# A ninth table picked on TensorE, transposes moved next to their block's products, and layers moved to later blocks

## The chip, the cores and the metric

The kernel runs on one core of a Trainium2 chip. The metric is the device time of one launch, in microseconds (us); lower is better.

## The reference

The kernel computes a recommendation tower for 512 samples. Each sample has a dense vector x of 128 numbers and 26 ids; id f selects a row of 128 numbers in table f. One table has 125,000 rows, eight have 12,500, eleven have 1,250 and six have 1,000.

```python
e = stack([tbl_f[ids[:, f]] for f in range(26)], axis=1)     # 512 x 26 x 128
sd = einsum('bfd,bd->bf', e, x)                              # 26 dots with x
pairs = einsum('bfd,bgd->bfg', e, e)[:, iu, ju]              # 325 pairs f < g
h = concatenate([x, sd, pairs, x], axis=1)                   # 512 x 607
h = maximum(h @ W_top1 + b_top1, 0)                          # 512
h = maximum(h @ W_top2 + b_top2, 0)                          # 256
y = h @ W_top3                                               # 1
```

Everything is float32.

## The kernel before

**Layout.** For each sample the kernel wants 27 vectors (x and 26 embeddings) as columns of `vecs`, 128 numbers down the partitions, 32 places per sample. There are two ways to bring an embedding there.

**Picked tables.** For the `HOT` tables (eight: six of 1,000 rows, two of 1,250) the whole table is loaded and rows are selected by matrix products (`pick`). SP loads a table in two DMAs (`load_table`), ScalarE rounds it to its high part (`round_table`), VectorE subtracts to get the low part. TensorE spreads the ids of a table over the partitions (`spread_ids`). VectorE makes one one-hot matrix of 125 x 512 for each eighth or tenth of the table (line 560), ScalarE makes the last two or three of them in two steps each (lines 700 and 708). TensorE multiplies each with the high and the low part (line 358). ScalarE copies the result to `vecs` (`place_pick`, line 684). A table of 1,250 rows has ten one-hots: seven on VectorE, three on ScalarE.

**Gathered tables.** For the other (`COLD`) tables GpSimd issues indirect DMAs, each of which gathers 128 rows into one of 19 ring places (`rows`, line 329). One gather holds 16 tables of 8 samples, or the remaining tables of as many samples as fit (`SPAN`). With 18 cold tables two remain, so a span has 64 samples, one gather of the remaining tables and 8 wide ones: 9 gathers for two blocks, 72 in all. TensorE transposes gathers in groups (`transposes(j)`, of `TG_SIZES[j]` gathers, line 384) into one of two PSUM banks, the even groups into the one and the odd groups into the other. VectorE copies the even groups to `vecs` (line 585), ScalarE the odd ones (line 689). `transposes(j)` waits until group j - 2 has been copied. GpSimd waits for the ring: gather g needs the transpose of gather g - 19.

**Blocks.** The 512 samples are 16 blocks of 32 (4 blocks are a tile). `gram(b)` (line 400) makes the products of all vectors of a block in 32 small matrix products into one of four PSUM banks. VectorE and ScalarE each read two of the four sample groups into `staging` (`read_block`, lines 620 and 744), which has two halves, used by tiles in turn. When a tile is read, SP folds the staging half into `dots` by ten DMAs (`fold`, line 259); `read_block(8)` and `read_block(12)` wait for the folds of tiles 0 and 1, and the fold of tile 2 waits until layer 1 of tile 0 has been done, since `dots` has two halves too. Blocks 14 and 15 go to `dots` by matrix products instead (`move`, line 420).

**Layers.** `layer_1_dense(t)` and `layer_1(t)` (lines 431 and 438) multiply 32 and 48 pieces of W_top1; `read_h1` (lines 600 and 728) is the bias and the maximum. `layer_2(t)` (line 450) needs h1, `layer_3(t)` (line 471) needs h2, and `layer_1_dense(t)` waits until y of the tile before has been read (`s_y_done`).

**Order.** All orders are written out by hand and each engine runs its own list in order. After pick i the groups `TG_DONE[i-1]` to `TG_DONE[i] - 1` are transposed; VectorE and ScalarE copy the groups of pick i - 2 in their iteration i, ScalarE behind `place_pick(i - 1)` and `round_table(i + 1)`. After the picks the blocks run; ahead of the products of block b the groups up to those of block b + 1 are transposed, one block ahead. `tg_of(b)` is the last group that block b needs. `LAYER_1`, `LAYER_2` and `LAYER_3` say behind which block the layers of tiles 0 and 1 stand.

The functions that the change touches:

Of the kernel before, what the change touches and what calls it, by code (L numbers as in the profile page):

```python
# [18 lines left out]

SLOTS = FIELDS + 1  # L20
PITCH = 32
HOT = [5, 6, 7, 16, 19, 24, 2, 3]
HOT_ROWS = [1000] * 6 + [1250] * 2
NHOT = len(HOT)
KP = 125
KTS = [r // KP for r in HOT_ROWS]
# [11 lines left out]
BLOCKS = BATCH // BLOCK  # L38
# [29 lines left out]
TGS = len(TG_SIZES)  # L68
TG_FIRST = [sum(TG_SIZES[:j]) for j in range(TGS)]

TG_DONE = [1, 2, 3, 4, 5, 7, 8, 9]


KS_ACT = [[6, 7] if k == 8 else [7, 8, 9] for k in KTS]
# [16 lines left out]
LAST = TILES - 1  # L91
BY_DMA = 2 * BLOCK

LAYER_1 = {9: 0, 12: 1}
LAYER_2 = {10: 0, 13: 1}
LAYER_3 = {11: 0}

FIRST_GROUPS = GROUPS - P // WIDE // QUADS

# [13 lines left out]
def tg_of(block):  # L113

    return TGS - 1 if block == BLOCKS - 1 else TG_SPAN * (block // SPAN_BLOCKS) + 1 + block % SPAN_BLOCKS
# [7 lines left out]
def build(nc, ins, out):  # L123
    with ExitStack() as ctx:
# [210 lines left out]
        def _(pe):  # L335
# [156 lines left out]
            done = TG_DONE[-1]  # L492
# [1 line left out]
            pe.wait_ge(s_pad_dve, 1)  # L494
            pe.wait_ge(s_pad_act, 1)
            for b in range(BLOCKS - 2):
                while done <= tg_of(min(b + 1, BLOCKS - 3)):
                    transposes(done)
                    done += 1
                gram(b, 0, GROUPS, tg_of(b))  # L500
                if b in LAYER_1:
                    if LAYER_1[b] == 0:
                        pe.wait_ge(s_w1, 16 * 5)
                        pe.wait_ge(s_fold, 1)
                    layer_1_dense(LAYER_1[b])
                    layer_1(LAYER_1[b])
                if b in LAYER_2:
                    if LAYER_2[b] == 0:
                        pe.wait_ge(s_w2, 16 * 3)
                    layer_2(LAYER_2[b])  # L510
                if b in LAYER_3:
                    layer_3(LAYER_3[b])

            b = BLOCKS - 2
            while done <= tg_of(b):
                transposes(done)
                done += 1
            layer_3(LAST - 2)
            gram(b, 0, GROUPS, TGS - 3)
            layer_1_dense(LAST - 1)  # L520
            layer_1(LAST - 1)
            transposes(TGS - 2)
            layer_2(LAST - 1)
            pe.wait_ge(s_select, 16)
            move(b)
            gram(b + 1, 0, FIRST_GROUPS, TGS - 2)
# [11 lines left out]
        def _(dve):  # L538
# [55 lines left out]
            done = TG_DONE[-1]  # L594
# [38 lines left out]
                nc.vector.tensor_copy(dots[:, LAST % 2, :, c0:c0 + BLOCK], moved()).then_inc(s_moved_read, 1)  # L633

            for b in range(BLOCKS - 2):
                while done <= tg_of(min(b + 1, BLOCKS - 3)):
                    place(done)
                    done += 1
                read_block(b)
                if b in LAYER_1:  # L640
                    read_h1(LAYER_1[b])
                if b in LAYER_2:
                    read_h2(LAYER_2[b])
                if b in LAYER_3:
                    read_y(LAYER_3[b])
            b = BLOCKS - 2
            while done <= tg_of(b):
                place(done)
                done += 1
            read_y(LAST - 2)  # L650
            read_block(b)
            read_h1(LAST - 1)
            place(TGS - 2)
            read_h2(LAST - 1)
            read_moved(b)
            read_block(b + 1)
            place(TGS - 1)
# [8 lines left out]
        def _(act):  # L666
# [85 lines left out]
                last.then_inc(s_diag_act, 1)  # L752

            for b in range(BLOCKS - 2):
                while done <= tg_of(min(b + 1, BLOCKS - 3)):
                    place(done)
                    done += 1
                read_block(b)
                if b in LAYER_1:
                    read_h1(LAYER_1[b])  # L760
                if b in LAYER_2:
                    read_h2(LAYER_2[b])
            b = BLOCKS - 2
            while done <= tg_of(b):
                place(done)
                done += 1
            read_block(b)
            read_h1(LAST - 1)
            place(TGS - 2)
            read_h2(LAST - 1)  # L770
            read_block(b + 1)
            place(TGS - 1)
            read_last_groups()
# [65 lines left out]
```

## Time and profile before

| | |
|---|---|
| three runs | 121.05, 121.2, 122.19 us, median 121.2 |
| profiled execution | 119.86 us, of which the span of the trace is 118.1 |
| TensorE products | 101.1 us busy, 86% of the span, 1070 instructions |
| TensorE weight loads | 79.7 us, 67% |
| VectorE | 71.2 us, 60% |
| ScalarE | 58.5 us, 50% |
| GpSimd | 73.7 us, 62% |
| granted clock, mean | 0.986 |

The profile is one execution. Times in it count from the start of the span. The difference between the profiled execution's time and its span, 1.8 us, lies around the traced instructions. Busy shares are means over stages: the picks fill roughly the first 56 us and the blocks and layers the rest. A timeline row merges neighbouring instructions of one kind, so the second number, the time it took, reaches a little into the next row; the distance of two starts is the better measure of a step's cost.

### The profile page before, as it was taken

What the parts mean: (1) busy time and instruction counts of PE and PEld (TensorE: products, weight loads), DVE (VectorE), ACT (ScalarE), POOL (GpSimd) and SP (SyncE); (2) the same over time, 40 slices, a digit from 0 to 9 for tenths busy, and PEclk for the clock granted to TensorE, in tenths of its full rate; (3) what the DMA queues carried; (4) which work ended last, traced back from release to release, by engine and by line L of the source; (5) the groups of instructions that cost most, each with busy time, mean ns of one, the idle gap of its engine ahead of it and who ended that gap; (6) DMA issues with size and microseconds to landing.
All of it is one profiled execution on the core that took longest, in us unless ns stands there. A gap on an engine that the chain in (4) does not pass through costs nothing.

```text
span 118.1 us, 2696 instructions
## 1 busy us (share of the span) xinstructions
PE 101.1 (86%) x1070; PEld 79.7 (67%) x1070; DVE 71.2 (60%) x131; ACT 58.5 (50%) x112; POOL 73.7 (62%) x81
## 2 busy tenths in 40 slices
PE   4999959999999989498899907998719999899892
PEld 4677625767556656286898806997519988797890
DVE  4599799999999999990586442224304254215021
ACT  5979581969877999502676430243402232313011
POOL 3777777777777776777777677677777770000000
PEclk9999999999999999999999998599999999999999
DMA  3998997394969311121213223221123221000000
GB/s 82 273 239 180 244 292 187 72 298 142 254 213 276 87 44 47 44 65 44 51 50 98 79 73 94 61 67 50 44 71 98 58 73 46 9 0 6 0 0 3
DMA packets 6654, 12.15 MB, mean 103 GB/s; under 512 B 2796, under 2 KB 3841, under 8 KB 6642
## 3 DMA queue, kind: packets, MB, share of 16 engines
q1 hardware_dynamic: 4322, 7.25, 23.3%
q0 software_dynamic: 2304, 4.72, 14.6%
q8 instruction: 8, 0.13, 0.4%
q14 instruction: 4, 0.03, 0.1%
q10 hardware_dynamic: 16, 0.02, 0.1%
HBM read 11.30 MB, written 0.00 MB: 96 GB/s over the span
## 4 chain that ended last, share of the span: by engine, by line
PE 48%; POOL 20%; DVE 14%; issue 10%; DMA 4%; POOLq 1%; ACT 0%; DVEq 0%
POOL rows L329 20%; PE ps_gram L358 13%; DVE one_hot L560 8%; PE ps_act L438 5%; PE ps_gram L400 5%; PE ps_dve L438 5%; DMA rows<-in_cold,gids 4%; PE ps_tp L384 3%; PE ps_tp L347 3%; DVE table_lo L569 3%; PE ps_act L431 3%; PE ps_gram L342 2%; PE ps_dve L450 2%; PE ps_dve L431 2%; PE ps_tp L462 2%
## 5 line engine op out<-in xcount | busy, mean ns | idle before, releaser
L329 POOL DMA_INDIRECT rows<-in_cold,gids x72 | 72.0, 1000 | 21.9 <-issue 20.1
L560 DVE TENSOR_SCALAR one_hot<-ps_gram,row_id 125x512 fp32r<-125x512 f32 x51 | 34.3, 740 | 1.5 <-PE ps_act L342 1.5
L358 PE MATMUL ps_gram<-one_hot,table_hi 125*128 125x512 f32 x68 | 29.0, 446 | 1.5 <-DVE one_hot L560 1.5
L358 PE MATMUL ps_gram<-one_hot,table_lo 125*128 125x512 f32 x68 | 26.7, 412 | 0.0
L384 PE MATMUL ps_tp<-ident,rows 128*128 128x128 f32 x72 | 12.3, 284 | 9.5 <-DMA rows<-in_cold,gids 7.2
L744 ACT COPY staging<-ps_gram 27x208 f32<-27x208 f32 (+1 forms) x32 | 10.4, 324 | 19.5 <-PE ps_gram L400 17.3
L620 DVE COPY staging<-ps_gram 27x208 f32<-27x208 f32 (+1 forms) x32 | 11.5, 361 | 12.0 <-PE ps_gram L400 10.3
L358 PEld LDWEIGHTS ps_gram<-one_hot,table_hi 125*128 125x128 f32 x68 | 13.0, 201 | 8.6 <-DVE one_hot L560 6.6
L400 PE MATMUL ps_gram<-vecs 128*59 128x52 f32 x512 | 16.7, 219 | 1.2 <-ACT vecs L684 0.7
L400 PEld LDWEIGHTS ps_gram<-vecs 128*59 128x59 f32 x512 | 15.0, 134 | 3.6 <-issue 1.3
L384 PEld LDWEIGHTS ps_tp<-ident,rows 128*128 128x128 f32 x72 | 8.0, 140 | 13.2 <-DMA rows<-in_cold,gids 7.9
L684 ACT COPY vecs<-ps_gram 128x512 f32<-128x512 f32 x8 | 8.5, 1066 | 14.4 <-PE ps_gram L358 14.4
L358 PEld LDWEIGHTS ps_gram<-one_hot,table_lo 125*128 125x128 f32 x68 | 13.5, 200 | 2.7 <-DVE table_lo L569 0.4
L585 DVE COPY vecs<-ps_tp 128x512 f32<-128x512 f32 (+1 forms) x13 | 7.0, 536 | 9.6 <-PE ps_tp L384 9.5
L569 DVE TENSOR_TENSOR table_lo<-table,table_hi 125x1024 fp32r<-125x1024 f32 (+1 forms) x8 | 10.3, 1282 | 0.1
L600 DVE TENSOR_SCALAR h<-ps_dve,b 128x128 f32<-128x128 f32 x8 | 2.4, 346 | 12.8 <-PE ps_dve L438 12.8
L708 ACT ACTIVATE one_hot<-staging 125x512 fp32r<-125x512 f32 x17 | 9.7, 625 | 0.0
L680 ACT CAST table_hi<-table 125x1024 fp32r<-125x1024 f32 (+1 forms) x8 | 8.8, 1106 | 1.0 <-DMA table<-in_tbl 1.0
L689 ACT COPY vecs<-ps_tp 128x512 f32<-128x512 f32 (+2 forms) x12 | 6.0, 499 | 3.4 <-PE ps_tp L384 3.3
L728 ACT ACTIVATE h<-ps_act,b 128x128 f32<-128x128 f32 x8 | 2.5, 364 | 9.3 <-PE ps_act L438 9.3
L438 PE MATMUL ps_act<-dots,w_dots 128*128 128x128 f32 x48 | 6.7, 295 | 0.4 <-DVE dots L633 0.4
L438 PEld LDWEIGHTS ps_act<-dots,w_dots 128*128 128x128 f32 x48 | 6.4, 212 | 0.5 <-DVE dots L633 0.5
(55 smaller groups left out, 90.5 us busy)
## 6 DMA issues: line engine op xcount, KB each, us to landing
table<-in_tbl SPq DMA_DIRECT2D x6, 448.0 KB
rows<-in_cold,gids POOLq DMA_INDIRECT x72, 2.8
table<-in_tbl SPq DMA_DIRECT2D x2, 560.0 KB
w_dots<-in_w_dots SPq DMA_DIRECT2D x3, 256.0 KB
w_dense<-in_w_dense SPq DMA_DIRECT2D x1, 512.0 KB
w<-in_W_top SPq DMA_DIRECT2D x1, 512.0 KB
table<-in_tbl SPq DMA_DIRECT2D x6, 52.0 KB
dense<-in_r_dense_features SPq DMA_DIRECT2D x1, 256.0 KB, 6.3
```

Source lines behind the costliest of these rows:

```text
L329: pool.indirect_dma_start(out=rows[:, g % ROW_RING, :], out_offset=None, in_=ins["cold"], in_offset=bass.IndirectOffsetOnAxis(ap=gids[:, g ...
L358: return pe.matmul(ps_pick[:, i % 2, :], part[0:KP, i % HL_RING, k * D:(k + 1) * D], one_hot[0:KP, (hot_first(i) + k) % HOT_RING, :], star ...
L384: last = pe.transpose(ps_tp[j % 2][:, k * P:(k + 1) * P], rows[:, (TG_FIRST[j] + k) % ROW_RING, :], ident[:, :])
L400: last = pe.matmul(ps_gram[at:at + USED, b % GRAM_RING if bank is None else bank, g * COLS:(g + 1) * COLS], vecs[:, p0 * PITCH:p0 * PITCH ...
L438: last = pe.matmul(ps_h1[o], w1_dots[:, j, o * P:(o + 1) * P], dots[:, t % 2, j, :], start=False, stop=(j == BAND_STEPS - 1), skip_group_c ...
L560: nc.vector.tensor_scalar(one_hot[0:KP, c % HOT_RING, :], ps_ids_dve[i % 2][0:KP, :], row_id[kt][0:KP, k:k + 1], None, ALU.is_equal).then_ ...
L569: nc.vector.tensor_sub(table_lo[0:KP, i % HL_RING, 0:n], table[0:KP, i % RAW_RING, 0:n], table_hi[0:KP, i % HL_RING, 0:n].bitcast(F32)).th ...
L620: last = nc.vector.tensor_copy(dst, src)
L680: nc.scalar.copy(table_hi[0:KP, i % HL_RING, 0:n], table[0:KP, i % RAW_RING, 0:n]).then_inc(s_hi, 1)
L684: nc.scalar.copy(places[:, :, 1 + i], ps_pick[:, i % 2, :]).then_inc(s_pick_placed, 1)
L708: nc.scalar.activation(one_hot[0:KP, c % HOT_RING, :], distance[0:KP, n, :], ACT.Relu, bias=1.0, scale=-1.0).then_inc(s_hot_act, 1)
L744: last = nc.scalar.copy(dst, src)
```

## The change

- Table 8 (1,250 rows) becomes the ninth picked table; 17 tables are gathered. One table remains beside the 16 wide ones, so a span is 128 samples with one gather of the remaining table and 16 wide ones: 17 gathers for four blocks, 68 in all. The groups are [1, 4, 4, 4, 4] for each span, the last being [1, 4, 4, 4, 3, 1], 21 groups instead of 25. `tg_of(b)` becomes 5 (b // 4) + 1 + b % 4, except for block 15.
- `TG_DONE` has nine entries; groups 4 and 5 are transposed after pick 4, and the picks end with group 9 (34 gathers).
- Up to block 8 the transposes stay one block ahead (`AHEAD = 9`). Block 9 transposes nothing, and from block 10 on a block's groups are transposed directly in front of its products, with the copies by VectorE and ScalarE in the same order.
- Layer 1 of tile 0 moves from behind block 9 to behind block 11, layer 2 from behind block 10 to behind block 11, layer 3 from behind block 11 to behind block 12. Within a block's turn layer 3 now stands ahead of layer 1.
- At block 14, layer 3 of tile 1 and layer 1 of tile 2 move ahead of the block's transposes, and layer 2 of tile 2 moves ahead of the transposes of the group after it.

```diff
--- before.py
+++ after.py
@@ -19,8 +19,8 @@
 
 SLOTS = FIELDS + 1
 PITCH = 32
-HOT = [5, 6, 7, 16, 19, 24, 2, 3]
-HOT_ROWS = [1000] * 6 + [1250] * 2
+HOT = [5, 6, 7, 16, 19, 24, 2, 3, 8]
+HOT_ROWS = [1000] * 6 + [1250] * 3
 NHOT = len(HOT)
 KP = 125
 KTS = [r // KP for r in HOT_ROWS]
@@ -68,7 +68,7 @@
 TGS = len(TG_SIZES)
 TG_FIRST = [sum(TG_SIZES[:j]) for j in range(TGS)]
 
-TG_DONE = [1, 2, 3, 4, 5, 7, 8, 9]
+TG_DONE = [1, 2, 3, 4, 6, 7, 8, 9, 10]
 
 
 KS_ACT = [[6, 7] if k == 8 else [7, 8, 9] for k in KTS]
@@ -91,9 +91,11 @@
 LAST = TILES - 1
 BY_DMA = 2 * BLOCK
 
-LAYER_1 = {9: 0, 12: 1}
-LAYER_2 = {10: 0, 13: 1}
-LAYER_3 = {11: 0}
+AHEAD = 9
+
+LAYER_1 = {11: 0, 12: 1}
+LAYER_2 = {11: 0, 13: 1}
+LAYER_3 = {12: 0}
 
 FIRST_GROUPS = GROUPS - P // WIDE // QUADS
 
@@ -494,10 +496,12 @@
             pe.wait_ge(s_pad_dve, 1)
             pe.wait_ge(s_pad_act, 1)
             for b in range(BLOCKS - 2):
-                while done <= tg_of(min(b + 1, BLOCKS - 3)):
+                while done <= tg_of(b + 1 if b < AHEAD else b):
                     transposes(done)
                     done += 1
                 gram(b, 0, GROUPS, tg_of(b))
+                if b in LAYER_3:
+                    layer_3(LAYER_3[b])
                 if b in LAYER_1:
                     if LAYER_1[b] == 0:
                         pe.wait_ge(s_w1, 16 * 5)
@@ -508,19 +512,17 @@
                     if LAYER_2[b] == 0:
                         pe.wait_ge(s_w2, 16 * 3)
                     layer_2(LAYER_2[b])
-                if b in LAYER_3:
-                    layer_3(LAYER_3[b])
 
             b = BLOCKS - 2
+            layer_3(LAST - 2)
+            layer_1_dense(LAST - 1)
+            layer_1(LAST - 1)
             while done <= tg_of(b):
                 transposes(done)
                 done += 1
-            layer_3(LAST - 2)
             gram(b, 0, GROUPS, TGS - 3)
-            layer_1_dense(LAST - 1)
-            layer_1(LAST - 1)
+            layer_2(LAST - 1)
             transposes(TGS - 2)
-            layer_2(LAST - 1)
             pe.wait_ge(s_select, 16)
             move(b)
             gram(b + 1, 0, FIRST_GROUPS, TGS - 2)
@@ -633,25 +635,25 @@
                 nc.vector.tensor_copy(dots[:, LAST % 2, :, c0:c0 + BLOCK], moved()).then_inc(s_moved_read, 1)
 
             for b in range(BLOCKS - 2):
-                while done <= tg_of(min(b + 1, BLOCKS - 3)):
+                while done <= tg_of(b + 1 if b < AHEAD else b):
                     place(done)
                     done += 1
                 read_block(b)
+                if b in LAYER_3:
+                    read_y(LAYER_3[b])
                 if b in LAYER_1:
                     read_h1(LAYER_1[b])
                 if b in LAYER_2:
                     read_h2(LAYER_2[b])
-                if b in LAYER_3:
-                    read_y(LAYER_3[b])
             b = BLOCKS - 2
+            read_y(LAST - 2)
+            read_h1(LAST - 1)
             while done <= tg_of(b):
                 place(done)
                 done += 1
-            read_y(LAST - 2)
             read_block(b)
-            read_h1(LAST - 1)
+            read_h2(LAST - 1)
             place(TGS - 2)
-            read_h2(LAST - 1)
             read_moved(b)
             read_block(b + 1)
             place(TGS - 1)
@@ -752,7 +754,7 @@
                 last.then_inc(s_diag_act, 1)
 
             for b in range(BLOCKS - 2):
-                while done <= tg_of(min(b + 1, BLOCKS - 3)):
+                while done <= tg_of(b + 1 if b < AHEAD else b):
                     place(done)
                     done += 1
                 read_block(b)
@@ -761,13 +763,13 @@
                 if b in LAYER_2:
                     read_h2(LAYER_2[b])
             b = BLOCKS - 2
+            read_h1(LAST - 1)
             while done <= tg_of(b):
                 place(done)
                 done += 1
             read_block(b)
-            read_h1(LAST - 1)
+            read_h2(LAST - 1)
             place(TGS - 2)
-            read_h2(LAST - 1)
             read_block(b + 1)
             place(TGS - 1)
             read_last_groups()

```

## Rows read from the trace of the kernel before

**Rows 1.** waits: engine, line, what it waited for; us in total, times, longest.

```profile
POOL rows L329 <- issue: 20.1, 66, 0.3
...
PE ps_tp L384 <- DMA rows<-in_cold,gids: 7.2, 3, 3.5
```

**Rows 2.** timeline of GpSimd: start us, us, engine, line; gathers 38 and 71.

```profile
55.36 0.94 POOL L329 DMA_INDIRECT rows<-in_cold,gids  x1 [0.30 <-issue]
...
96.57 0.94 POOL L329 DMA_INDIRECT rows<-in_cold,gids  x1 [0.30 <-PE ps_tp L384]
```

**Rows 3.** the page's DMA issues: count and median us to landing.

```profile
rows<-in_cold,gids POOLq DMA_INDIRECT x72, 2.8
```

**Rows 4.** timeline of VectorE, picks 6 and 7 (one-hots, low part).

```profile
42.80 4.69 DVE L560 TENSOR_SCALAR one_hot<-ps_gram,row_id 125x512 fp32r<-125x512 f32 x7
47.41 1.48 DVE L569 TENSOR_TENSOR table_lo<-table,table_hi 125x1280 fp32r<-125x1280 f32 x1
...
49.01 3.38 DVE L560 TENSOR_SCALAR one_hot<-ps_gram,row_id 125x512 fp32r<-125x512 f32 x5
```

**Rows 5.** timeline of ScalarE between picks 4 and 6.

```profile
36.24 1.08 ACT L684 COPY vecs<-ps_gram 128x512 f32<-128x512 f32 x1 [1.54 <-PE ps_gram L358]
...
38.30 0.25 ACT L689 COPY vecs<-ps_tp 128x128 f32<-128x128 f32 x1
```

**Rows 6.** timeline of TensorE, last pick and first block products.

```profile
50.03 0.63 PE L384 MATMUL ps_tp<-ident,rows 128*128 128x128 f32 x4 [1.67 <-ACT vecs L689]
...
54.92 0.40 PE L358 MATMUL ps_gram<-one_hot,table_lo 125*128 125x512 f32 x1
...
56.46 4.54 PE L400 MATMUL ps_gram<-vecs 128*59 128x52 f32 x160 [0.70 <-ACT vecs L684]
```

**Rows 7.** timeline of the SP queue, the first fold's ten issues.

```profile
60.99 7.49 SPq L259 DMA_DIRECT2D dots<-staging  x10
```

**Rows 8.** timeline of ScalarE, first reading of block 8.

```profile
69.64 0.66 ACT L744 COPY staging<-ps_gram 27x208 f32<-27x208 f32 x2 [1.92 <-DMA dots<-staging]
```

**Rows 9.** timeline of TensorE, two transposes that waited for rows.

```profile
71.59 0.66 PE L384 MATMUL ps_tp<-ident,rows 128*128 128x128 f32 x4 [3.53 <-DMA rows<-in_cold,gids]
...
87.97 0.66 PE L384 MATMUL ps_tp<-ident,rows 128*128 128x128 f32 x4 [2.90 <-DMA rows<-in_cold,gids]
```

**Rows 10.** timeline of TensorE, layers, products, transposes, the move.

```profile
73.28 1.23 PE L431 MATMUL ps_act<-dense_t,w_dense 128*128 128x128 f32 x4
...
78.44 0.60 PE L384 MATMUL ps_tp<-ident,rows 128*128 128x128 f32 x4
...
84.47 0.60 PE L471 MATMUL ps_dve<-h,w 128*1 128x128 f32 x4
...
97.72 1.08 PE L400 MATMUL ps_gram<-vecs 128*59 128x52 f32 x32 [0.26 <-DVE vecs L585]
98.72 0.71 PE L431 MATMUL ps_act<-dense_t,w_dense 128*128 128x128 f32 x4
...
102.40 0.49 PE L384 MATMUL ps_tp<-ident,rows 128*128 128x128 f32 x3
103.35 1.13 PE L450 MATMUL ps_dve<-h,w 128*128 128x128 f32 x8 [0.46 <-DVE h L600]
...
105.31 0.69 PE L420 MATMUL ps_gram<-staging,select 27*32 27x32 f32 x54
105.94 0.86 PE L400 MATMUL ps_gram<-vecs 128*59 128x52 f32 x24
```

**Rows 11.** timeline of VectorE, reading of y, copy of four gathers.

```profile
85.36 0.28 DVE L610 COPY y<-ps_dve 1x128 f32<-1x128 f32 x1
...
96.97 0.69 DVE L585 COPY vecs<-ps_tp 128x512 f32<-128x512 f32 x1 [1.08 <-PE ps_tp L384]
```

**Rows 12.** by stretch: us, busy us (count) per engine, granted clock, DMA share, GB/s.

```profile
73.30:74.30 1.00, 1.00 (x7) 1.00 (x5) 0.41 (x2) 0.41 (x2) 0.70 (x2) 0.50 0.20 59
...
88.00:89.50 1.50, 1.50 (x36) 1.33 (x36) 0.69 (x1) 0.00 (x0) 1.20 (x2) 1.00 0.31 96
```


## The prediction

> **What bounds the kernel now.** I read the waits first, then each engine's timeline. GpSimd issues 72 gathers with only its own 0.30 us of issue between them [rows 1], one every 1.25 us ((96.57 - 55.36)/33, gathers 38 and 71, counted from 0, of [rows 2]), and rows are there 2.8 us after an issue [rows 3]. TensorE waits three times for rows, 7.2 us in all [rows 1], the longest until 71.59 and 87.97 us [rows 9]. That is the second half. In the first half VectorE makes one-hots without a gap until 52.4 us [rows 4]. From 88 us TensorE runs nearly without a pause to the end [rows 9, 10]: the last rows land near 97.51 + 2.8 = 100.3 us, and their transpose comes only after 105.94. So the chain is VectorE (picks), GpSimd (gathers) until 88 us, then TensorE.
>
> **Step 1, gathers.** 17 gathered tables make 4 spans of 17 gathers, 68 instead of 72. The last issue starts 4 x 1.25 = 5.0 us earlier, at 91.6. Block 10 needs gather 46 (start 55.36 + 8 x 1.25 = 65.4, rows there at 69.1), block 11 gather 50, block 12 gather 55 (80.3), block 13 gather 59 (85.3), block 14 gather 63 (90.3), block 15 gather 67 (95.3). The ring of 19 holds nobody up: gather 53 (start 74.1) needs the transpose of gather 34, which is at 68 us below, and gathers 58, 62 and 66 have 8 us and more.
>
> **Step 2, the ninth pick.** VectorE gains seven one-hots, 4.61 us (start 42.80 to 47.41), one low part, 1.40 (47.41 to 48.81), and copies four gathers instead of one after pick 5, +0.4: its last one-hot moves from 52.4 to 58.8 [rows 4]. Behind it stand the seventh pair and three more pairs of products, 8 x 0.235 us, so the last product ends at 60.6 instead of 55.15 (54.92 + 0.23), and the products of the blocks, 1.31 us behind, start at 61.9 instead of 56.46 [rows 6]: **+5.45**. A new wait lies inside: after pick 4 TensorE now transposes groups 4 and 5, and group 5 needs group 3 copied, which ScalarE does only behind the pick's own copy and the rounding of table 6 (36.24 to 38.30), and then with some 0.6 for four gathers (0.69 on VectorE, [rows 11]): 38.9 instead of 37.2 [rows 5]. It replaces the 1.67 us wait for ScalarE ahead of pick 7 [rows 6], since there the pair of odd groups is gone; VectorE is by then the later one again, so I cost it at 0 (bounds 0 and 1.7). ScalarE's three one-hots, its rounding and the copy of the pick (1.0 us) fit in its idle time ahead of 55.35; the table's 640 KB are issued at 38 us and used at 50: 0. Bounds of the step: 4.7 (ten pairs of products alone, 20 x 0.235) and 6.9.
>
> **Step 3, blocks 0 to 9.** 34 gathers are transposed before the blocks, so blocks 0 to 6 run at 0.9 us each, to 68.2. Then groups 10, 11 (0.7), block 7 (1.0), group 12 (0.6), blocks 8 and 9: the transposes of group 13 end at 73.0. 34 transposes stand here instead of 45, -1.65 at 0.15 each.
>
> **Step 4, a wait that nobody sees today.** Block 8 is the first that overwrites a staging half: its readers wait for the fold of tile 0. The fold starts 4.53 us after the blocks (60.99 against 56.46); SP spends 7.49 us on its ten issues, and the data are there at 69.64, 8.65 after the start [rows 6 to 8]. ScalarE lost 1.92 us to it, but beside TensorE's wait for rows. Now the rows come early and the fold late: start 66.4, landed 75.1. The copy of group 13 stands on ScalarE behind the readings of blocks 8 and 9. Before, the copy stood one block ahead; now it directly precedes block 10. So: 75.1 + 0.66 + 0.7 + 0.62 = 77.1 for block 10, where TensorE could have gone on at 73.6 with the copy alone: a stall of **4.1 us**, of which 3.5 are the fold's. The interval is SP's issue time, not bytes. The Trainium skill, "DMA: Bandwidth & Descriptors", section "Issuing engines are not separate DMA queues", says that the time the sequencer takes to start a DMA is usually small beside the DMA itself; the row disagrees (7.49 of 8.65 us), and by that rule, as an estimate, the fold would be in by 70 and the 3.5 us gone (rival B).
>
> **Step 5, from block 10 to the first part of block 15.** Start to start, from [rows 10, 11]: products of a block 1.0; both parts of layer 1 3.68 (98.72 to 102.40); layer 2 1.96; transposes 0.6, or 1.35 to the block's products when the copy is exposed (five gathers: 1.5); layer 1 to layer 2 with only the reading between 0.95; layer 3 to the next layer 1 1.2, because layer 1 waits for y to be read (84.47 to 85.64). Block 10 at 77.1; block 11's copy is behind VectorE's reading of block 10: 2.6, 79.7. Then 1.0 + 3.68 + 0.95 + 1.96 (layers 1, 2 of tile 0) = 87.3; 1.5 to block 12, 88.8; 1.0 + 1.2 + 3.68 = 94.7; 1.35 + 1.0 + 1.96 (block 13, layer 2) = 99.0; 0.5 for h2 + 0.95 + 3.68 = 104.1; 1.35 + 1.0 + 1.96 (block 14, layer 2) = 108.4; three transposes 0.45, the move 0.63: block 15 at 109.5 instead of 105.94, **+3.6**. Every row is there in time: nothing waits for a gather after 62 us. The layers of tile 0, placed for such waits, now fill none, and each exposed copy, reading of h1 and of y is paid. The tail is the same work. SP's second fold is issued by 81.4, the third starts when layer 1 of tile 0 has read its half (84.4) and lands at 93, needed at 100.5; the last lands at 106, needed at 114: 0.
>
> **Step 6, the clock.** After the 3.53 us wait the granted clock was 0.50, the 1.2 GHz level, for a stretch in which layer 1 of tile 0 stood; after 2.90 us it stayed at 1.00 [rows 9, 12]. A wait of 4.1 us is nearest to the first. That layer took 5.16 us (73.28 to 78.44) against 3.68 later (98.72 to 102.40) [rows 10]: 1.5 us lost. Here the slow stretch would hold two blocks' products and waits for copies; between 0 and 1.5 I take **0.9**. The Trainium skill, "TensorE: Matmul & The Clock Gate", section "HAM oscillation — how this bites in real kernels", says that long idle gaps between bursts of products put the clock back; this trace agrees.
>
> **Sum.** +3.6 + 0.9 = +4.5 on a profiled execution of 119.86 us (span 118.1): 124.4. The three timed runs have their median at 121.2, 1.3 higher, and no lower than 121.05; I put the difference on the median: 125.7.
>
> **Rivals.**
> A. *The same without the slow clock*: 121.2 + 3.6 = 124.8. For it: the 2.90 us wait cost nothing. Chance 0.25; the forecast has 0.50.
> B. *The fold does not hold block 10* (SP issues faster, or the readers get through): TensorE goes on at 73.6, no slow clock, +0.1: 121.3. Against it: the 1.92 us wait is in the trace. Chance 0.10.
> C. *Faster: TensorE's chain has slack.* Rows no longer wait (-7.2), 11 transposes fewer behind the picks (-1.65), +5.45 for the pick: -3.4, 117.8. The mechanism is that the hand-offs of step 5 lie beside other work as today. It decides if block 10 starts before 74 us and blocks 11 to 14 follow their transposes within 0.3 us. Against it, in the new order nothing stands between the transposes and their block. The Trainium skill, "Perfetto Trace Analysis", section "Identifying the Most-Contended Engine", calls the busy share of products a poor measure of distance from the bound; a TensorE that looks full may have room, which speaks for C. Chance 0.07.
> D. *Slower still*: the pick costs its upper bound (+1.45) and the slow clock comes twice or over layer 1 (+1.5): 128.6. Chance 0.08.
> E. *That layers sit where TensorE waits for rows* is true only if rows are late; then the last block would follow the gathers, 5.0 us earlier; this is C's side and inside its chance.
>
> **Numbers.** Likeliest 125.7, own range 124.3 to 127.2 (step 2 from 4.7, clock 0 to 1.5). The range 122.3 to 127.6 takes in A, half-sized folds and half-exposed copies; B, C and D lie outside, together 0.25 less what of B and D spreads in. A measurement of this kernel tells 1%, 1.2 us, from no change. Faster by over 1%: C, 0.07. Within 1%: B, 0.10. Slower: 0.83.
>
> **What would show it.** Block products start near 61.9 (step 2). No wait of TensorE for gathered rows after them, and the last gather at 91.6 (step 1). The transposes of group 13 done near 73, a wait of 4 us for ScalarE's copy, ScalarE itself waiting for the fold until 75 (step 4). Gaps of 0.7 to 0.9 us ahead of blocks 11 to 14 (step 5). Granted clock 0.50 in a stretch around 77 to 82 (step 6). The prediction is wrong if the picks end before 59 us, or if block 10 starts before 75.

## The result, and the profile after

The changed kernel takes 127.28 us (median of 4 runs, 126.42 to 127.7); the kernel before, with one more run, 121.12 (120.48 to 122.19). The ratio is 1.049, 95% interval 1.0395 to 1.0585: **slower by about 5%**. The profiled execution took 127.06 us, its span is 125.2 and its mean granted clock 0.959. Here and below the ratios use only those executions that lie within 1.5% of the fastest of their kernel, the medians use all of them, so a ratio can differ a little from the quotient of two medians.

The page of the changed kernel: busy time, share of the span and count by engine; then the granted clock in 40 slices of 3.13 us, in tenths; then, of the waits view, what TensorE, ScalarE and VectorE waited for around the blocks (us in total, times, longest).

```profile
PE 106.6 (85%) x1088; PEld 83.8 (67%) x1088; DVE 77.2 (62%) x137; ACT 63.3 (51%) x118; POOL 69.9 (56%) x77
...
PEclk9999999999999999999999995558999999999999
```

```profile
PE ps_gram L402 <- issue: 5.1, 2, 4.4
...
ACT staging L746 <- DMA dots<-staging: 4.8, 1, 4.8
...
DVE staging L622 <- DMA dots<-staging: 4.0, 1, 4.0
...
PE ps_gram L402 <- DVE vecs L587: 2.7, 4, 0.9
...
PE ps_tp L386 <- ACT vecs L691: 1.6, 1, 1.6
```

TensorE no longer waits for gathered rows at all (7.2 us before, [rows 1]). In their place stands one wait of 4.4 us of a block's products, put down to issue. Both readers name its cause: ScalarE and VectorE stood 4.8 and 4.0 us for the DMAs that fold `staging` into `dots`. Inside this wait, at 75.3 us, the clock falls, and it stays down for three slices and a part of a fourth.

The timelines of the changed kernel (start us, us, engine, line): TensorE from the last picks to the first part of block 15; ScalarE, the SP queue and the last gather of GpSimd.

```profile
61.93 6.28 PE L402 MATMUL ps_gram<-vecs 128*59 128x52 f32 x224 [0.67 <-ACT vecs L686]
...
72.67 0.66 PE L386 MATMUL ps_tp<-ident,rows 128*128 128x128 f32 x4
77.71 1.84 PE L402 MATMUL ps_gram<-vecs 128*59 128x52 f32 x32 [4.38 <-issue]
79.48 1.12 PE L386 MATMUL ps_tp<-ident,rows 128*128 128x128 f32 x4
81.39 1.85 PE L402 MATMUL ps_gram<-vecs 128*59 128x52 f32 x32 [0.78 <-DVE vecs L587]
83.17 1.22 PE L433 MATMUL ps_act<-dense_t,w_dense 128*128 128x128 f32 x4
...
88.92 1.13 PE L452 MATMUL ps_dve<-h,w 128*128 128x128 f32 x8 [0.79 <-DVE h L602]
...
92.27 1.07 PE L402 MATMUL ps_gram<-vecs 128*59 128x52 f32 x32 [0.78 <-DVE vecs L587]
...
94.50 0.71 PE L433 MATMUL ps_act<-dense_t,w_dense 128*128 128x128 f32 x4 [0.62 <-DVE y L612]
...
99.49 1.08 PE L402 MATMUL ps_gram<-vecs 128*59 128x52 f32 x32 [0.72 <-issue]
...
109.12 1.07 PE L402 MATMUL ps_gram<-vecs 128*59 128x52 f32 x32 [0.86 <-DVE vecs L587]
...
113.12 0.86 PE L402 MATMUL ps_gram<-vecs 128*59 128x52 f32 x24
```

```profile
75.65 1.35 ACT L746 COPY staging<-ps_gram 27x208 f32<-27x208 f32 x4 [4.83 <-DMA dots<-staging]
77.02 0.59 ACT L691 COPY vecs<-ps_tp 128x512 f32<-128x512 f32 x1
...
66.46 7.48 SPq L261 DMA_DIRECT2D dots<-staging  x10
...
91.63 0.94 POOL L331 DMA_INDIRECT rows<-in_cold,gids  x1 [0.30 <-PE ps_tp L386]
```

Read in order of time: TensorE is done with group 13's transposes at 73.3. ScalarE can only copy them at 77.02, behind its readings of blocks 8 and 9, which waited until 75.65 for the fold that SP began at 66.46. So block 10 starts at 77.71. Its 32 products, at the lower clock, then take 1.84 us instead of 1.07, and those of block 11 too. Blocks 11 to 14 each follow a gap of 0.7 to 0.9 us. The last gather is issued at 91.63, five us earlier than before [rows 2], and nobody waits for it.

The same by stretch (us, busy us and count of PE, PEld, DVE, ACT, POOL, granted clock, DMA share, GB/s):

```profile
61.90:73.00 11.10, 10.83 (x332) 10.27 (x333) 6.89 (x18) 6.23 (x18) 8.36 (x10) 1.00 0.28 72
73.00:77.70 4.70, 0.33 (x3) 0.11 (x2) 1.46 (x4) 1.89 (x5) 3.65 (x4) 0.74 0.29 75
77.70:85.40 7.70, 6.91 (x78) 6.32 (x79) 2.15 (x5) 1.30 (x4) 5.70 (x7) 0.50 0.27 70
...
88.90:113.10 24.20, 20.36 (x286) 18.39 (x287) 6.30 (x17) 5.60 (x16) 2.84 (x3) 1.00 0.09 25
```

From 77.7 to 85.4 the granted clock is 0.50, the 1.2 GHz level; the whole slow stretch runs from 75.3 to 85.5, 10.2 us, against 3.4 us in the kernel before (73.0 to 76.4, of which [rows 12] show a part). Three of the four executions have a mean clock of 0.959; the fourth, at 126.42 us, has 0.973, which would be some 6.7 us at 0.50 (an estimate: 0.027 of its span of 124.6 us, doubled).

### The profile page after: what moved, and what is told of

Its sections match the earlier page's. It is cut to its first block, busy times and chain, and to the rows that moved or that the text cites. A ratio compares the mean times of both kernels' runs of the same rounds, so it can differ in the third digit from the quotient of the medians.

```text
span 125.2 us, 2748 instructions
## 1 busy us (share of the span) xinstructions
PE 106.6 (85%) x1088; PEld 83.8 (67%) x1088; DVE 77.2 (62%) x137; ACT 63.3 (51%) x118; POOL 69.9 (56%) x77
## 4 chain that ended last, share of the span: by engine, by line
PE 79%; DVE 9%; issue 7%; ACT 3%; POOL 1%; POOLq 0%; ACTq 0%; DVEq 0%
PE ps_gram L360 32%; PE ps_gram L402 14%; PE ps_tp L386 6%; PE ps_act L440 5%; PE ps_dve L440 4%; PE ps_gram L344 3%; PE ps_dve L452 3%; PE ps_act L433 3%; DVE vecs L587 2%; PE ps_act L452 2%; PE ps_dve L433 2%; DVE staging L622 2%; PE ps_tp L464 1%; PE ps_tp L349 1%; DVE ones_row L542 1%
## 5 line engine op out<-in xcount | busy, mean ns | idle before, releaser
L331 POOL DMA_INDIRECT rows<-in_cold,gids x68 | 68.7, 1010 | 20.7 <-issue 18.9
L562 DVE TENSOR_SCALAR one_hot<-ps_gram,row_id 125x512 fp32r<-125x512 f32 x58 | 39.0, 742 | 1.5 <-PE ps_act L344 1.5
L360 PE MATMUL ps_gram<-one_hot,table_hi 125*128 125x512 f32 x78 | 32.7, 438 | 1.2 <-DVE one_hot L562 1.2
L360 PE MATMUL ps_gram<-one_hot,table_lo 125*128 125x512 f32 x78 | 30.0, 403 | 0.0
L402 PEld LDWEIGHTS ps_gram<-vecs 128*59 128x59 f32 x512 | 16.3, 144 | 10.7 <-issue 5.9
L360 PEld LDWEIGHTS ps_gram<-one_hot,table_hi 125*128 125x128 f32 x78 | 14.5, 195 | 9.4 <-DVE one_hot L562 7.1
L360 PEld LDWEIGHTS ps_gram<-one_hot,table_lo 125*128 125x128 f32 x78 | 15.1, 194 | 2.8
L571 DVE TENSOR_TENSOR table_lo<-table,table_hi 125x1024 fp32r<-125x1024 f32 (+1 forms) x9 | 11.7, 1304 | 0.0
L710 ACT ACTIVATE one_hot<-staging 125x512 fp32r<-125x512 f32 x20 | 11.3, 623 | 0.0
L702 ACT ACTIVATE staging<-ps_act,minus_row_id 125x512 f32<-125x512 f32 x11 | 6.8, 674 | 0.0
```

The source lines that it names most:

```text
L331: pool.indirect_dma_start(out=rows[:, g % ROW_RING, :], out_offset=None, in_=ins["cold"], in_offset=bass.IndirectOffsetOnAxis(ap=gids[:, g ...
L360: return pe.matmul(ps_pick[:, i % 2, :], part[0:KP, i % HL_RING, k * D:(k + 1) * D], one_hot[0:KP, (hot_first(i) + k) % HOT_RING, :], star ...
L402: last = pe.matmul(ps_gram[at:at + USED, b % GRAM_RING if bank is None else bank, g * COLS:(g + 1) * COLS], vecs[:, p0 * PITCH:p0 * PITCH ...
L562: nc.vector.tensor_scalar(one_hot[0:KP, c % HOT_RING, :], ps_ids_dve[i % 2][0:KP, :], row_id[kt][0:KP, k:k + 1], None, ALU.is_equal).then_ ...
L571: nc.vector.tensor_sub(table_lo[0:KP, i % HL_RING, 0:n], table[0:KP, i % RAW_RING, 0:n], table_hi[0:KP, i % HL_RING, 0:n].bitcast(F32)).th ...
L710: nc.scalar.activation(one_hot[0:KP, c % HOT_RING, :], distance[0:KP, n, :], ACT.Relu, bias=1.0, scale=-1.0).then_inc(s_hot_act, 1)
```

## The experiments

Ratios are against the kernel before, run on the same chip (its medians there: 121.86 us for e1 to e4, 121.35 for e5 to e8, 121.0 for e9 to e12). The changed kernel itself was timed only beside the first result, so its distance to a variant is taken between two chips.

| kernel | us | ratio, 95% interval |
|---|---|---|
| changed kernel | 127.28 | 1.049 (1.0395 to 1.0585) |
| e1 changed, third staging | 121.68 | 1.0063 (0.9999 to 1.0126) |
| e2 changed, stall filled, 28 products | 126.43 | 1.0452 (1.0266 to 1.0638) |
| e3 changed, transposes always ahead | 124.75 | 1.0298 (1.0078 to 1.0517) |
| e4 before, third staging | 121.27 | 1.0032 (0.9975 to 1.009) |
| e5 nine tables, old order | **116.16** | **0.9651 (0.9575 to 0.9726)** |
| e6 eight tables, new order | 124.95 | 1.0383 (1.0304 to 1.0463) |
| e7 nine tables, third staging, layers at 10 and 11 | 116.45 | 0.9668 (0.9569 to 0.9768) |
| e8 changed, stall filled, 18 products | 125.77 | 1.0442 (1.0347 to 1.0536) |
| e9 nine tables, direct transposes, old layers | 119.88 | 0.9938 (0.9889 to 0.9987) |
| e10 e5 with even groups | 116.45 | 0.9646 (0.9592 to 0.97) |
| e11 changed, old layers | 120.84 | 1.0018 (0.9973 to 1.0062) |
| e12 e7 with even groups | 116.63 | 0.9667 (0.9619 to 0.9714) |

My theory: the loss is the fold wait that nothing fills (step 4), the exposed copies (step 5) and the slow clock (step 6), and the ninth table by itself is a gain. The rivals: the fold wait is there but does not matter; the ninth pick costs what it saves.

**e1: the changed kernel without the fold wait.** A third staging buffer lies in the memory of the raw table, which is dead after the picks; a half is then overwritten first in tile 3. The diff is a cut; VectorE's wait changes in the same way, and `fold` and `move` take the buffer from `stages`.

```diff
+        spare = table[:, :, :].rearrange("p a b -> p (a b)")[:, 0:FIELDS * P].rearrange(
+            "p (f c) -> p f c", f=FIELDS)
+        stages = [staging[:, 0, :, :], staging[:, 1, :, :], spare]
...
-                if b % PER_TILE == 0 and t >= 2:
-                    act.wait_ge(s_dots[t - 2], 16 * len(BANDS))
+                if b % PER_TILE == 0 and t >= STAGES:
+                    act.wait_ge(s_dots[t - STAGES], 16 * len(BANDS))
```

> The changed kernel with a third staging buffer (in the raw table's memory, free after the picks), so that the readings of block 8 no longer wait for the fold of tile 0 and those of block 12 wait for it instead. Fold theory: ScalarE's 4.8 us wait for the fold is gone, the products of block 10 start near 74.1 us instead of 77.7, TensorE never idles over 2 us there, so the granted clock stays at 1.00: 3.6 us of stall and 2.9 us of slow clock less, 120.8 us, the time of the kernel before. Rival (the cost is the ninth pick and the exposed copies, the fold wait only stands beside them): at most 1 us less, over 126.

Measured: 121.68 us, 5.6 less than the changed kernel and 0.9 more than expected. The timeline of e1, ScalarE and TensorE:

```profile
74.47 0.66 ACT L750 COPY table<-ps_gram 27x208 f32<-27x208 f32 x2 [1.93 <-remote]
75.16 0.59 ACT L695 COPY vecs<-ps_tp 128x512 f32<-128x512 f32 x1
...
75.84 1.85 PE L406 MATMUL ps_gram<-vecs 128*59 128x52 f32 x32 [2.55 <-issue]
```

No reader waits for a DMA any more, and in this execution block 10 starts 1.9 us earlier than in the changed kernel, not 3.5. ScalarE and VectorE both stand until 74.47 for the products of block 9, whose last one is recorded as ended 1.8 us before that; why the news came so late is open. But this execution is not the usual one (123.29 us, mean clock 0.986). Its clock was at 0.50 for 3.4 us, from 75.2 on, and blocks 10 to 12 took 12.67 us, start to start, instead of 14.56. In seven of the ten executions of e1 the mean clock was 0.999 or 1.00, with spans of 119.4 to 120.4 us, median 119.7: usually the whole slow stretch goes with the fold wait. These seven also say more of the fold's own cost: 119.7 less the 12.1 us behind the first part of block 15 and less the 32.6 us that lie between block 10 and it at full clock (e2 below) puts block 10 near 75.0, an estimate, so about 2.7 us of the stall are the fold's there. The fold is what turns a short pause into the long one.

**e4: the same buffer in the kernel before.**

> The kernel before with the third staging buffer. Theory that the fold wait was covered there by TensorE's wait for rows: ScalarE's 1.9 us wait for the fold goes, the three waits of TensorE for rows stay at 7.2 us, time unchanged at 121.1. Rival (the fold already cost time before): 1 us or more less.

121.27 us, ratio 1.0032: no difference. The wait of [rows 8] was covered, as step 4 read it; the buffer is worth something only in the new order.

**e2 and e8: the stall filled.** `fill(n)` issues n products of the identity into a free bank. They keep TensorE busy and change nothing that is computed. The function was in the kernel already, and only the call is new.

```diff
+                if b == 10:
+                    fill(28)          # e8: fill(18)
                 gram(b, 0, GROUPS, tg_of(b))
```

> The changed kernel with 28 dummy products of 128 x 128 (about 4.0 us at full clock) between the transposes of group 13 and the products of block 10, where TensorE waits 4.4 us. The stall stays, only its idleness goes. Clock theory: granted clock 1.00 throughout, blocks 10 and 11 and layer 1 of tile 0 at full pace, 2.9 us less: 124.4 us. Rival (the slow clock comes from the sparse stretch behind the stall, or costs nothing because TensorE waits for copies there anyway): 127 us or, with the filler in the way, slightly more.

> The changed kernel with 18 dummy products in the stall instead of 28. The 28 took 6.4 us and ended 2.2 us behind the changed kernel's start of block 10 (79.9 against 77.7), with the clock at 1.00 throughout. 18 take 4.1 us and end inside the stall: clock theory 2.9 us less than the changed kernel, 124.3 us. Rival (the slow clock costs little because waits for copies absorb it): 126 us or more.

Measured: 126.43 and 125.77 us. Of e2, the timeline of TensorE and ScalarE, and two stretches (columns as above):

```profile
73.56 6.42 PE L349 MATMUL ps_tp<-ident 128*128 128x128 f32 x56
79.90 1.07 PE L402 MATMUL ps_gram<-vecs 128*59 128x52 f32 x32
...
77.51 1.35 ACT L748 COPY staging<-ps_gram 27x208 f32<-27x208 f32 x4 [6.35 <-DMA dots<-staging]
```

```profile
73.50:79.90 6.40, 6.40 (x59) 6.28 (x56) 1.46 (x4) 1.89 (x5) 4.88 (x6) 1.00 0.33 87
79.90:85.00 5.10, 4.12 (x82) 3.77 (x82) 2.15 (x5) 1.30 (x4) 3.88 (x5) 1.00 0.25 67
```

The clock stays at 1.00 and a block's products stay at 1.07 us. From block 10 to the first part of block 15 e2 takes 32.60 us (79.90 to 112.50) against 35.41 in the changed kernel (77.71 to 113.12): **the slow clock costs 2.8 us**. The fill gives 2.2 of it back, since block 10 starts that much later: I had reckoned 28 products as 4 us, and they took 6.4. So the time of e2 alone, between the 124.4 of the theory and the 127 of the rival, decides nothing; the distance of the blocks does. In e8 eighteen took 4.18 us and fitted, 32.53 us came out for the same distance, and still block 10 stood at 80.08. The timeline of TensorE in e8:

```profile
39.55 0.45 PE L386 MATMUL ps_tp<-ident,rows 128*128 128x128 f32 x1 [1.57 <-ACT vecs L693]
39.69 1.19 PE L360 MATMUL ps_gram<-one_hot,table_hi 125*128 125x512 f32 x2
...
74.54 4.18 PE L349 MATMUL ps_tp<-ident 128*128 128x128 f32 x36
...
80.08 1.08 PE L402 MATMUL ps_gram<-vecs 128*59 128x52 f32 x32 [1.36 <-issue]
```

Two things shifted it. This execution lost 1.1 us in the picks, where the clock fell to 0.50 for 3.4 us with a wait of 1.57 us. And the readers got the fold 15.0 us after the start of the blocks (15.3 in e2), against 13.7 in the changed kernel. Why it came later with a fill is open. So e8 missed its number, and its 125.77 us lies nearer to the 126 of the rival than to the 124.3 of the theory; its two executions at a mean clock of 0.998 and 0.999 took 125.6 and 125.11. What bears out the size of the slow clock is the distance from block 10 to block 15, which e2 and e8 have alike, 32.6 and 32.5 us.

**e3: transposes always a block ahead.**

```diff
-                while done <= tg_of(b + 1 if b < AHEAD else b):
+                while done <= tg_of(min(b + 1, BLOCKS - 3)):
```

> The changed kernel with the transposes one block ahead in all blocks, as before the change; the layers stay where the change puts them. Exposed-copy theory: gaps of 0.7 to 0.9 us ahead of blocks 11, 12 and 13 go, and block 10 starts 0.7 us earlier (near 77.0, still behind the fold, ScalarE's copy now ahead of its reading of block 9): 3.3 us less, 124.0. The clock still falls, since the stall is still 3.6 us. Rival (the copies lie in the shadow of other waits): 127.

124.75 us, 0.75 more than expected. The timeline of TensorE in e3 (this execution took 126.0 us, the three others 123.8 to 125.19, with the same mean clock of 0.971 or 0.972):

```profile
76.82 1.07 PE L402 MATMUL ps_gram<-vecs 128*59 128x52 f32 x32 [3.02 <-issue]
...
81.12 1.11 PE L386 MATMUL ps_tp<-ident,rows 128*128 128x128 f32 x4 [2.85 <-DMA rows<-in_cold,gids]
```

The exposed copies ahead of blocks 11 to 13 go, but the transposes a block ahead ask for gathered rows before they have landed, and TensorE stands 2.85 us with layer 1 queued behind it. The slow clock lasts 6.8 us. Direct transposes therefore do something in this order of the layers: they move the demand for rows to when rows are there, for the price of an exposed copy each.

**e6: the order alone, with eight tables.** The changed kernel with `HOT`, `HOT_ROWS` and `TG_DONE` of before. **e5: the ninth table alone.** The kernel before with

```diff
-HOT = [5, 6, 7, 16, 19, 24, 2, 3]
-HOT_ROWS = [1000] * 6 + [1250] * 2
+HOT = [5, 6, 7, 16, 19, 24, 2, 3, 8]
+HOT_ROWS = [1000] * 6 + [1250] * 3
...
-TG_DONE = [1, 2, 3, 4, 5, 7, 8, 9]
+TG_DONE = [1, 2, 3, 4, 6, 7, 8, 9, 10]
```

> The changed kernel with eight picked tables: only the new order of transposes and layers. Order theory: block products start at 56.5 as before, block 10 waits for rows until 71.9 and then for its copy, layers and copies are exposed from there, block 15 near 108.1 instead of 105.9 and a slow clock behind the waits: 123.3 to 125.3 us. Rival (the order pays where rows are late and only the ninth table spoils it): 121 us or less.

> The kernel before with the ninth picked table alone: transposes one block ahead and all layers where they were. Order theory (the pick costs 5.45 us and buys back the waits for rows, the new order is what makes it slow): block products start at 61.9; layer 1 of tile 0 stands behind block 9 and fills the wait for the fold except some 1.3 us (it needs the fold itself); block 10 near 79, copies hidden, the first part of block 15 near 101.6 instead of 105.9, 116.9 to 118.5 us. Rival (the ninth pick is the cost): 121 us or more, near 126.

e6 takes 124.95 us, e5 **116.16** (115.8 to 116.18). The timeline of TensorE in e6, and its longest slow stretch:

```profile
71.48 1.11 PE L386 MATMUL ps_tp<-ident,rows 128*128 128x128 f32 x4 [2.48 <-DMA rows<-in_cold,gids]
73.39 1.85 PE L402 MATMUL ps_gram<-vecs 128*59 128x52 f32 x32 [0.79 <-DVE vecs L587]
```

```profile
70.90:84.60 13.70, 10.35 (x93) 9.31 (x94) 2.25 (x6) 2.14 (x6) 10.35 (x12) 0.50 0.24 65
```

With eight tables the rows are late. TensorE waits 2.48, 0.79, 1.23 and 0.76 us in the 10 us ahead of block 11, the clock falls inside the first of these waits, and it stays at 0.50 for 13.7 us, to the middle of layer 1. Of e5 the timeline of TensorE and ScalarE, and the stretch in which the changed kernel stalls:

```profile
62.15 6.28 PE L400 MATMUL ps_gram<-vecs 128*59 128x52 f32 x224 [0.67 <-ACT vecs L684]
...
73.53 0.71 PE L431 MATMUL ps_act<-dense_t,w_dense 128*128 128x128 f32 x4
75.80 1.60 PE L438 MATMUL ps_act<-dots,w_dots 128*128 128x128 f32 x12 [1.11 <-DMA dots<-staging]
...
79.11 1.07 PE L400 MATMUL ps_gram<-vecs 128*59 128x52 f32 x32
...
102.23 0.86 PE L400 MATMUL ps_gram<-vecs 128*59 128x52 f32 x24
...
75.84 0.66 ACT L744 COPY staging<-ps_gram 27x208 f32<-27x208 f32 x2 [4.79 <-DMA dots<-staging]
```

```profile
73.50:78.60 5.10, 3.98 (x37) 3.77 (x34) 1.46 (x4) 2.53 (x7) 3.88 (x5) 1.00 0.30 78
```

ScalarE waits for the fold as long as in the changed kernel (4.79 us, until 75.84). But TensorE has layer 1 of tile 0 in that stretch and pauses only 1.11 us, and the clock stays at 1.00, in all four executions. Block 10 starts at 79.11 with 3.68 us of layer work already done, and no block from 10 to 13 waits for a copy. The ninth pick costs its 5.7 us (62.15 against 56.46 of [rows 6]) and returns more: the waits for rows and the slow clock that followed them. The rival of a pick that costs what it saves falls. The time lies below the 116.9 to 118.5 us that I expected, although the first part of block 15 came at 102.23 and not at 101.6: I had again put 1.3 us on the profiled time for the median, and with the clock at 1.00 each time there is no such distance.

**e9 and e11: the rest of the order, piece by piece.** e9 is e5 with the direct transposes alone (`tg_of(b + 1 if b < 9 else b)` on all three engines); e11 adds to e9 the new order at block 14, which makes it the changed kernel with

```diff
-LAYER_1 = {11: 0, 12: 1}
-LAYER_2 = {11: 0, 13: 1}
-LAYER_3 = {12: 0}
+LAYER_1 = {9: 0, 12: 1}
+LAYER_2 = {10: 0, 13: 1}
+LAYER_3 = {11: 0}
```

> Nine picked tables, all layers in the old order, transposes directly in front of their block's products from block 10 on. Exposed-copy theory: each of blocks 10 to 13 waits some 0.75 us more for its copy, 3.1 us over nine tables in the old order (116.2): 119.3 us, clock at 1.00. Rival (the placement of the transposes is what makes the changed kernel slow): 123 us or more.

> The changed kernel with only the layers of tiles 0 and 1 back behind blocks 9 to 11 (the direct transposes and the new order at block 14 stay). Layer-placement theory: layer 1 of tile 0 fills the wait for the fold again, so the stall ahead of block 10 and the slow clock behind it go; left over nine tables in the old order (116.2) are the copies (3.1) and block 14 (1.1): 120.4 us. Rival (the direct transposes or block 14 cause the loss): 124 us or more.

119.88 and 120.84 us. The timeline of TensorE in e9, the products of blocks 10 to 13:

```profile
79.95 1.07 PE L400 MATMUL ps_gram<-vecs 128*59 128x52 f32 x32 [0.72 <-issue]
...
84.23 1.07 PE L400 MATMUL ps_gram<-vecs 128*59 128x52 f32 x32 [0.78 <-DVE vecs L585]
...
87.31 1.08 PE L400 MATMUL ps_gram<-vecs 128*59 128x52 f32 x32 [0.79 <-DVE vecs L585]
...
93.31 1.08 PE L400 MATMUL ps_gram<-vecs 128*59 128x52 f32 x32 [0.72 <-issue]
```

Four gaps, 0.72 + 0.78 + 0.79 + 0.72 = 3.0 us, where e5 has none; with 0.44 more of the fold wait that is nearly all of e9's 3.7 us over e5. e11, with the order at block 14, loses 1.0 us more. And in e11 layer 1 is back in the fold's wait:

```profile
75.70 1.61 PE L440 MATMUL ps_act<-dots,w_dots 128*128 128x128 f32 x12 [1.83 <-DMA dots<-staging]
...
79.81 1.08 PE L402 MATMUL ps_gram<-vecs 128*59 128x52 f32 x32 [0.72 <-issue]
```

Its mean clock is 1.000. Three dictionary entries put back are worth 6.4 us (127.28 to 120.84).

**e7, e10, e12: can e5 be bettered?** e7 is e5 with the third staging buffer and `LAYER_1 = {10: 0, 12: 1}`, `LAYER_2 = {11: 0, 13: 1}`; e10 is e5 with `TG_DONE = [1, 2, 3, 4, 5, 6, 7, 8, 9]`, one group per pick; e12 has both.

> Nine picked tables and the old order, with the third staging buffer and layer 1 of tile 0 behind block 10 instead of 9, layer 2 behind 11. Fold theory: with the readings free and the layer one block later no engine waits for the fold any more; 1.3 us less than nine tables in the old order alone, 115.6 to 117 us. Rival (the fold wait is fully hidden there by layer 1): the same as that kernel.

> Nine picked tables in the old order, with one group of transposes after each pick (TG_DONE 1 to 9), so that TensorE no longer waits 1.56 us for ScalarE after pick 4; group 9 goes between blocks 6 and 7. Theory that VectorE bounds the picks and swallows that wait: the same time, 116.2 us, but no slow clock at 39 us in any execution. Rival (the wait counts): 1 us or more less.

> Nine picked tables, the old order with layer 1 of tile 0 behind block 10 and layer 2 behind 11, third staging buffer, one group after each pick. Adding the two small gains: 115.5 us. Rival (layer 3 of tile 0 straight behind layer 2, with the reading of h2 exposed, gives back what the later layer 1 gains): 116.2 us, no better than nine tables in the old order.

116.45, 116.45 and 116.63 us: none better than e5. The 1.3 us expected of e7 and the 115.5 us expected of e12 did not come, and the rivals of both held. The wait behind pick 4, which e10 takes away, was indeed worth nothing, as step 2 costed it. In e7 layer 3 comes straight behind layer 2, and the reading of h2 is exposed there:

```profile
85.03 0.60 PE L475 MATMUL ps_dve<-h,w 128*1 128x128 f32 x4 [0.46 <-ACT h L737]
```

That leaves e5 as the simplest of four that cannot be told apart, 3.5% below the kernel before. It was timed four times; e10 and e12, with six each, have ratios of 0.9646 and 0.9667 with intervals that end below 0.972.

## Why the prediction was right, and where it missed

The forecast was slower, 125.7 us with 122.3 to 127.6. Measured were 127.28: the direction and the range held, and the likeliest time is 1.6 us low. The range held by 0.3 us only, and with luck. Its reasons (half-sized folds, half-exposed copies) all point down, and the sum's own range, up to 127.2, was missed by 0.1. That own range does not come out of its stated bounds either: step 2 from 4.7 and a clock term of 0 to 1.5 give about 124.1 to 126.3. And an error of 2.7 us in the sum was partly hidden by 1.1 us too much in the step from the profile to the median.

| step | predicted | measured |
|---|---|---|
| 1 last gather | 91.6 | 91.63, no wait for rows |
| 2 block products start | 61.9 | 61.93 |
| 3 transposes of group 13 end | 73.0 | 73.3 |
| 4 fold starts, readers go on | 66.4, 75.1 | 66.46, 75.65 |
| 4 block 10 | 77.1 | 77.71 |
| 5 and 6, block 10 to 12 | 11.7, and 0.9 for the clock | 14.56 |
| 5 block 12 to first part of 15 | 20.7 | 20.85 |
| first part of block 15 | 110.4 with the clock | 113.12 |

**Steps 1 to 3** came out within 0.3 us. In step 1 I added the 2.8 us of a landing [rows 3] to an issue's end, though it counts from its start; the rows had time to spare either way. The wait behind pick 4, costed at nothing, is there (1.56 us at 38.85) and is absorbed; e10 shows it.

**Step 4** was right in mechanism, 0.6 us short in time. e5 and e11 show it from the other side: with layer 1 in the gap TensorE waits 1.1 and 1.8 us for the same fold. SP spent 7.48 of the 9.2 us from 66.46 to 75.65 on ten issues. By the rule of the Trainium skill that I set against it ("DMA: Bandwidth & Descriptors", "Issuing engines are not separate DMA queues") the sequencer's time would be small; the measurement disagrees again. What step 4 had too large is the fold's part of the stall. Without the fold block 10 could not have started at 73.6, since the copy also stands behind ScalarE's reading of block 9; by the prediction's own terms it is 74.1, as e1 was then expected. The profiled execution of e1 has 75.84, its seven usual ones give about 75.0: about 2.7 us of the stall were the fold's, not 3.5.

**Step 5** held: four exposed copies, 0.78, 0.78, 0.72 and 0.86 us, and the exposed reading of y, 0.62. e9 prices the copies without the rest.

**Step 6 failed in size.** I took 0.9 us for the slow clock, with 1.5 as the upper bound, from the one example of [rows 9, 10], a slow stretch that lasted 3.4 us. It lasted 10.2 us here and cost 2.8 (e2) or 2.9 (14.56 less 11.7). The bound assumed that the new slow stretch would be as long as the old one, and only its content would change. The Trainium skill, "TensorE: Matmul & The Clock Gate", section "HAM oscillation — how this bites in real kernels", describes a kernel that waits for data between bursts of products and starts each burst at the lower clock again; e6, where waits recur and the clock stays at 0.50 for 13.7 us, fits that.

**The sum.** Block 15 came 2.7 us later than 110.4: 0.6 in step 4, 2.0 in step 6, 0.15 in step 5. The tail was the same, 12.1 us from there to the span's end against 12.2 before. One error went the other way: I put 1.3 us on the profiled time for the median, and the changed kernel's median stands 0.2 above its profile. For the kernel before, that distance went at least in part with the clock: its executions at a mean clock of 0.986, the profiled one among them, took 119.65 to 119.99 us, those at 0.970 to 0.972 took 120.06 to 122.12. So it was no constant to carry over. 2.7 us less these 1.1 is the 1.6 us of the miss.

**The rivals.** A (no slow clock) gave 124.8; filled, without the fill's delay, the kernel would be near 127.3 - 2.8 = 124.5, an estimate from e2, but the clock does fall. B falls with ScalarE's 4.8 us. D's first half is false (the pick cost 5.47 us, not 6.9) and its second is nearly what happened: the slow stretch reached over two blocks and half of layer 1, and cost 2.8. E's condition is not met, as no row was late. C's mechanism, hand-offs that lie beside other work, so that the ninth pick pays, does not hold in the changed kernel, but it is what e5 is: 116.16, below even C's 117.8. That a TensorE busy for 86% of the span may have room was an inference; for this kernel e5 shows that it has.

**Where the 6.2 us come from**, in medians, some of them from different chips: the ninth table gives 5 us (121.1 to 116.2); direct transposes take 3.7 (e9), the order at block 14 takes 1.0 (e11), and the later layers of tile 0 take 6.4 (changed kernel). Of that last term 2.8 are the clock; 1.2 are layer 3 and its y in front of the next layer 1 (block 12 to 15: 20.85 us against 19.63 in e11), and the rest, some 2.4, is the fold's stall that nothing fills and the hand-off between the two layers, 0.79.

**What stays open:** why block 9's products are announced 1.8 us late in the profile of e1, why the fold arrives 1.3 to 1.6 us later with a fill, and what makes a slow stretch last 3.4 us at one time and 10.2 at another.

## What to carry to other kernels

When a change makes data arrive earlier, work that was placed in the old wait should move only if the next resource in line is free there as well: here it was `staging`, whose half is free only when the fold has read it, and layer 1 was already covering that wait. Price a new stall together with what the clock does in and behind it, here 2.8 us on top of a stall of 4.4, and take the pieces of a combined change apart before it is dropped: one piece alone was 3.5% faster. Four exposed copies of 0.75 us are a wait of 3.0 us, only spread out (e9).

## What the runs showed of the hardware that I had not expected

- **Slow stretches differ much in length.** With waits of 3.53 us in the kernel before [rows 9], 2.55 in e1 and 1.57 in e8 the clock was at 0.50 for 3.4 us; with 4.4 us in the changed kernel for 10.2, and in e6 for 13.7. The place alone does not decide it: one of the four executions of the changed kernel itself has a mean clock that fits some 6.7 us. 32 products of a block take 1.07 us at 1.00 and 1.85 at 0.50.
- **The clock can fall while TensorE still waits**, as in the changed kernel, e1 and e6, or only after it is at work again, as in the kernel before, where the wait ended at 71.59 and the clock fell at 73.0.
- **The same wait does not always bring the clock down.** The 1.6 us wait behind pick 4 did so in the profile of e8 and not in that of the changed kernel; the executions of the kernel before have mean clocks from 0.942 to 0.986, those of e5 and e10 1.00 each time. These two are also steadier: e5's four times lie within 0.4 us and e10's six within 1.0, against 3.5 us for the kernel before.
- **A product of the identity stands as two instructions and takes 0.23 us** (28 of them 6.4 us, e2), where a transpose of the same shape takes 0.15.
- **The end of a product's record is not always its announcement.** Both readers usually start 0.2 us behind it; in the kernel before they read block 7 1.1 us behind (67.06 against 65.99), and in the profiled execution of e1 block 9 1.8 us.
